# A transformer block's attention kernel: q ahead of k and v in the prologue, another bank for block 1's turned keys, and another model for the order of the work

**Trace summary.** One profiled execution on the slowest core, in us unless ns is written; L12 is line 12 of the kernel. 1 busy time (PEld: TensorE's weight loads), 2 busy tenths in 40 slices (PEclk: granted clock), 3 DMA queues, 4 the chain that ended last, 5 costly groups with the idle time before them and its releaser, 6 DMA issues.

```text
span 98.6 us, 2709 instructions; the slowest of 8 cores (95.4 to 98.6 us)
## 1 busy us (share of the span) xinstructions
PE 87.0 (88%) x1083; PEld 53.9 (55%) x1083; DVE 70.5 (71%) x158; ACT 56.2 (57%) x134; POOL 15.9 (16%) x56
## 2 busy tenths in 40 slices
PE   5939998998796997998799999899989999897890
PEld 5839986977594643453344444334534444255780
DVE  4236397977962989999999899998997550515641
ACT  3226253387235660959219873989687999990020
POOL 6600870052213111000100101001001020000200
PEclk9999999999999999999999999999999999999999
DMA  1970000001111200000000000000000000001001
GB/s 12 230 225 16 0 7 0 3 0 66 55 67 60 70 16 2 1 4 0 10 2 0 0 7 2 2 0 7 0 2 0 7 2 0 0 7 53 0 3 53
DMA packets 2140, 2.44 MB, mean 25 GB/s; under 512 B 464, under 2 KB 1744, under 8 KB 2128
## 3 DMA queue, kind: packets, MB, share of 16 engines
q1 hardware_dynamic: 1820, 1.81, 6.2%
q10 hardware_dynamic: 308, 0.46, 1.9%
HBM read 1.19 MB, written 0.26 MB: 15 GB/s over the span
## 4 chain that ended last, share of the span: by engine, by line
PE 61%; DVE 23%; DMA 6%; issue 3%; ACT 2%; ACTq 1%; DVEq 0%
PE o_ps L804 16%; DVE mx L1132 12%; PE st L783 7%; PE s1p L755 7%; DMA x_sb<-in_x 6%; PE st L594 5%; DVE mx_late L1132 4%; PE o_ps L610 4%; PE misc L700 3%; PE s1p L783 2%; PE s1p L760 2%; ACT probs L950 1%; PE misc L783 1%; DVE x_sb L1025 1%; ACTq L920 1%
## 5 line engine op out<-in xcount | busy, mean ns | idle before, releaser
L1132 DVE TENSOR_REDUCE mx<-s1p 128x2 f32<-128x1024 f32 (+3 forms) x32 | 30.8, 1017 | 4.4 <-PE s1p L760 3.6
L950 ACT ACTIVATE probs<-st 128x512 f32<-128x512 f32 (+1 forms) x53 | 27.7, 560 | 10.8 <-PE st L786 5.8
L804 PE MATMUL o_ps<-probs,v_sb 128*32 128x256 f32 (+3 forms) x384 | 23.1, 334 | 0.6 <-DVE o_turned L1153 0.4
L755 PE MATMUL s1p<-k_sb,q_sb 64*128 64x512 bf16 (+3 forms) x88 | 15.7, 332 | 2.0 <-DVE mx L1132 1.4
L783 PE MATMUL st<-q_sb,k_sb 64*128 64x512 bf16 (+3 forms) x60 | 15.1, 327 | 0.4 <-ACT probs L950 0.3
L804 PEld LDWEIGHTS o_ps<-probs,v_sb 128*32 128x32 f32 x384 | 8.6, 108 | 9.3 <-ACT probs L950 4.6
L594 PE MATMUL st<-ones 128*128 128x128 bf16 x154 | 12.4, 244 | 1.1 <-DVE ones L1145 1.1
L1132 DVE TENSOR_REDUCE mx_late<-s1p 128x2 f32<-128x1024 f32 (+3 forms) x16 | 12.2, 810 | 0.1
L594 PEld LDWEIGHTS st<-ones 128*128 128x128 bf16 x154 | 11.0, 112 | 1.8 <-DVE ones L1145 1.1
L755 PEld LDWEIGHTS s1p<-k_sb,q_sb 64*128 64x128 bf16 x88 | 5.1, 93 | 8.2 <-issue 3.8
L783 PEld LDWEIGHTS st<-q_sb,k_sb 64*128 64x128 bf16 x60 | 4.9, 93 | 7.9 <-ACT probs L950 4.4
(11 more groups left out here) (149 smaller groups left out, 118.8 us busy)
## 6 DMA issues: line engine op xcount, KB each, us to landing
x_sb<-in_x SPq DMA_DIRECT2D x2, 256.0 KB, 6.0
q_sb<-q_parts SPq DMA_DIRECT2D x8, 64.0 KB
first_sb<-in_first ACTq DMA_DIRECT2D x1, 256.0 KB, 5.7
q_sb<-q_parts SPq DMA_DIRECT2D x8, 32.0 KB
out<-out_sb SPq DMA_DIRECT2D x2, 128.0 KB, 1.7
second_sb<-in_second SPq DMA_DIRECT2D x1, 201.0 KB, 6.6
third_sb<-in_third ACTq DMA_DIRECT2D x1, 192.0 KB, 6.6
q_sb<-mT SPq DMA_DIRECT2D x7, 4.0 KB
```

Of the source, the lines that this page charges most:

```text
L755: last = mm(s1p[n % 2][:, at:at + width], q_rows(u)[half(f), i % BSTEPS, :], k_sb[half(f), lo:lo + width], start=True, stop=own >= width)
L804: last = mm(o_ps[32 * h:32 * h + 32, QT * first:BLK_OWN], v_sb[:, j, :], pr, start=(e == 0 and n == 0), stop=(e == len(S2[c]) - 1 and n == ...
L950: nc.scalar.activation(probs[:, s % PROBS, f, 0:width], st_bank[item[2]][:, 0:width], ACT.Exp, scale=SCALE).then_inc(exp_done, 1)
L1132: last = v.tensor_reduce(dst[:, :, i % BSTEPS], s1p[n % 2][:, :].rearrange("p (f w) -> p f w", f=PAIRS)[:, :, off:off + width], axis=AX.X, ...
```

**Timings so far.**

| | before |
|---|---|
| median of 3 runs | 100.71 us (100.7 to 100.8) |
| profiled execution, its own time | 100.74 us |
| span of its slowest core | 98.6 us (cores 95.4 to 98.6) |
| TensorE matmul busy | 87.0 us (88%) |
| VectorE busy | 70.5 us (71%) |
| ScalarE busy | 56.2 us (57%) |
| GpSimd busy | 15.9 us (16%) |
| granted TensorE clock | 1.0 on every core |

**Computes.**

```python
def attn(x):                       # 16 heads of 8; k and v are shared by all heads
    latent = x @ Wc_down           # 128 -> 64
    q = (latent @ Wq_up).reshape(Bsz, Tlen, 16, 8)
    k, v = split(latent @ Wkv_up)  # 8 + 8
    att = jnp.einsum('bthd,bsd->bhts', q, k) / np.sqrt(8)
    att = softmax(where(causal, att, -inf))
    return jnp.einsum('bhts,bsd->bthd', att, v).reshape(Bsz, Tlen, C) @ Wc_proj

def ffn(x):
    return jnp.real(ifft(fft(x) @ w)) + bias

x = x + 0.5 * ffn(layernorm(x))
x = x + attn(layernorm(x))
x = x + 0.5 * ffn(layernorm(x))
```

**Change tried.** In the prologue, the product q0 of the first unit and its cast on ScalarE (q_top) come ahead of the second block's statistics and of the product for k and v; the q product and q_less come ahead of the casts of k and v, and several casts are in another order. The turned keys of block 1 are written to `misc`, the bank of the small jobs, in place of `o_ps`, and no longer wait for the copy of v out of `o_ps`; the first value products and their fills wait for that copy in place of the turned keys. The first group of fills has 44 in place of 34, the others are changed too. In `Plan`, the two row halves with a time each and the cost of turning between shapes are gone: every product is added to one time of TensorE, and a first-sweep item no longer takes one half ahead of the other. The constants that say how the engines stand at the end of the prologue are changed.

```diff
--- before.py
+++ after.py
@@ -97,15 +97,14 @@
 ACT_TOOK = {"ln3g": .6, "z3T": .3, "mT": .2}
 POOL_TOOK = {"max": .6}
 HAND, EXP_TOOK, END_TOOK, MAX_TOOK = .3, .055, .2, 2
-TURN_IN, TURN_OUT = .1, .11
-GUARD_ST, FIRST_READ, FIRST_MAX = .1, (-3.1, -2.4, -1.2), 2.7
-FIRST_BUSY = {"act": 2.55, "dve": .85, "pool": 3.1}
-Q_AT, Q1_AT, KEYS_AT = 1.3, 7.0, 1.0
+GUARD_ST, FIRST_READ, FIRST_MAX = .1, (-2.65, -1.95, -.75), 2.6
+FIRST_BUSY = {"act": 2.8, "dve": 1.0, "pool": 3.4}
+Q_AT, Q1_AT, KEYS_AT = 1.5, 6.9, 1.1
 LEAD = 3
 ST_BANKS = 4
 MISC_BANK = 6
 FILL = 128
-FILLS = 34, 6, 6, 28, 12, 2, 34, 8, 6
+FILLS = 44, 6, 6, 28, 5, 10, 10, 6, 8, 4
 FILL_TOOK, WARM, WARM_FIRST, WARM_END = FILL / 2400, .4, .9, .6
 
 
@@ -117,14 +116,14 @@
             ("job", "zT", 1), ("do", "w4", 0), ("post", "zT", 1), ("do", "w5", 0), ("job", "ffn", 1),
             ("post", "ffn", 0), ("do", "ln2a", 0), ("do", "ln2g", 0), ("do", "w6", 0),
             ("fill", FILLS[3]), ("do", "ln2b", 0), ("job", "z2T", 0), ("post", "z2T", 0), ("fill_side", FILLS[4]),
-            ("post", "ffn", 1), ("do", "ln2a", 1), ("do", "ln2g", 1), ("do", "ln2d", 1),
-            ("job", "kv", 0), ("fill", FILLS[5]), ("job", "q0", 0), ("post", "kv", 0), ("act", "q_top", 0),
-            ("job", "q", 0), ("act", "q_cast", 0), ("dve", "q_less", 0), ("job", "kT", 0), ("post", "kT", 0),
-            ("dve", "q_rest", 0), ("act", "q_next", 0), ("dve", "ln2n", 0), ("act", "ln2n", 2), ("act", "ln2n", 3),
-            ("dve", "q_first", 0), ("act", "q_cast_rest", 0), ("pool", "q_last", 0), ("fill", FILLS[6]),
-            ("s1", 0, None), ("s1", 1, None), ("job", "z2T", 1), ("post", "z2T", 1), ("s1", 2, None), ("max", 0),
-            ("fill", FILLS[7]), ("job", "q", 1), ("act", "q_cast", 1), ("job", "kv", 1), ("fill", FILLS[8]),
-            ("job", "mT", 0), ("dve", "q_rest", 1), ("post", "mT", 0), ("post", "kv", 1), ("act", "q_cast_rest", 1),
+            ("job", "q0", 0), ("act", "q_top", 0), ("post", "ffn", 1), ("do", "ln2a", 1), ("do", "ln2g", 1),
+            ("do", "ln2d", 1), ("job", "kv", 0), ("job", "q", 0), ("dve", "q_less", 0), ("act", "q_next", 0),
+            ("post", "kv", 0), ("act", "q_cast", 0), ("fill", FILLS[5]), ("job", "kT", 0), ("post", "kT", 0),
+            ("dve", "q_first", 0), ("dve", "ln2n", 0), ("act", "ln2n", 2), ("act", "ln2n", 3), ("dve", "q_rest", 0),
+            ("act", "q_cast_rest", 0), ("pool", "q_last", 0), ("fill", FILLS[6]),
+            ("s1", 0), ("s1", 1), ("fill", FILLS[7]), ("job", "z2T", 1), ("post", "z2T", 1), ("fill", FILLS[8]),
+            ("s1", 2), ("max", 0), ("job", "q", 1), ("act", "q_cast", 1), ("job", "kv", 1), ("fill", FILLS[9]),
+            ("job", "mT", 0), ("post", "mT", 0), ("dve", "q_rest", 1), ("post", "kv", 1), ("act", "q_cast_rest", 1),
             ("pool", "q_last", 1)]
 
 
@@ -143,36 +142,19 @@
         self.q_at, self.k_at, self.v_at = {0: Q_AT, 1: Q1_AT}, {0: 0.0}, {}
         self.max_at, self.taken_at = {0: FIRST_MAX}, {}
         self.turned = [0, 0]
-        self.half, self.shape = [0.0, 0.0], "rows"
         self.st_last = {}
         self.at(KEYS_AT, self.turn_keys)
 
     def turn_keys(self):
 
         self.items.append(("job", "kT", 1))
-        self.whole(.35)
+        self.pe += .35
         self.items.append(("post", "kT", 1))
         ready = max(FIRST_BUSY["act"] - .6, self.pe + HAND) + .7
-        self.k_at[1] = self.v_at[0] = self.v_at[1] = ready
+        self.k_at[1] = self.v_at[0] = self.v_at[1] = self.misc_at = ready
 
     def at(self, when, what):
         self.events.append((when, next(self.order), what))
-
-    def whole(self, took):
-
-        start = max(self.pe, *self.half) + (TURN_OUT if self.shape == "strips" else 0.0)
-        self.shape = "rows"
-        self.pe = start + took
-        self.half = [self.pe, self.pe]
-
-    def in_rows(self, f, columns, pieces, after=0.0):
-
-        if self.shape == "strips":
-            self.pe, self.shape = self.pe + TURN_OUT, "rows"
-        start = max(self.pe, self.half[f], after)
-        self.half[f] = start + columns / 2400 + .01 * pieces
-        self.pe = start + (columns / 2400 if pieces > 1 else 0.0) * .8
-        return self.half[f]
 
     def on(self, engine, ready, took):
         if engine == "dve":
@@ -212,7 +194,7 @@
         self.jobs.remove(entry)
         _, _, name, key, after = entry
         self.items.append(("job", name, key))
-        self.whole(PE_TOOK[name])
+        self.pe += PE_TOOK[name]
         self.misc_at = 1e9
 
         def post():
@@ -238,20 +220,10 @@
         n = self.n_s1
         u, t = SLOT[n]
         slot = S1[UNITS[u][0]][t]
+        self.items.append(("s1", n))
         own = sum(lo <= P * i < lo + width for i, lo, width, _ in slot)
-        columns, pieces = s1_width(slot) + P * own, len(slot) + own
-        if max(self.half) > self.pe + .05 and abs(self.half[0] - self.half[1]) > .05:
-            first = self.half.index(min(self.half))
-            self.items.append(("s1", n, first))
-            self.in_rows(first, columns, pieces)
-            self.in_rows(1 - first, columns, pieces)
-        else:
-            self.items.append(("s1", n, None))
-            at = self.pe
-            self.in_rows(0, columns, pieces)
-            self.pe, self.shape = at, "rows"
-            self.in_rows(1, columns, pieces)
-        self.red_end.append(self.on("dve", max(self.half) + HAND, .06 * len(slot) + 2 * s1_width(slot) / 960))
+        self.pe += (s1_width(slot) + P * own) / 2400 + .02
+        self.red_end.append(self.on("dve", self.pe + HAND, .06 * len(slot) + 2 * s1_width(slot) / 960))
         self.n_s1 += 1
         if SLOTS_UPTO[u] == n + 1:
             self.met(u)
@@ -299,9 +271,9 @@
         self.items.append(("st", n, bank, self.st_last.get(bank, -1)))
         self.st_last[bank] = n
         own = sum(j == BSTEPS * UNITS[u][0] + first for j, first, _ in S2[UNITS[u][0]][e])
-        done = self.in_rows(n % 2, width + P * own, len(S2[UNITS[u][0]][e]) + own)
+        self.pe += (width + P * own) / 2400 + .02
         slot = self.pv_end[s - PROBS] if s >= PROBS else 0.0
-        self.exp_end.append(self.on("act", max(done + HAND, slot + HAND), EXP_TOOK + width / 1200))
+        self.exp_end.append(self.on("act", max(self.pe + HAND, slot + HAND), EXP_TOOK + width / 1200))
         if bank == MISC_BANK:
             self.misc_at = self.exp_end[-1] + END_TOOK
         self.n_st += 1
@@ -320,9 +292,7 @@
         u, e = GROUP[s]
         c, g = UNITS[u]
         self.items.append(("pv", s))
-        start = max(self.pe, *self.half) + (TURN_IN if self.shape == "rows" else 0.0)
-        self.pe, self.shape = start + s2_width(S2[c][e]) / 2 * 4 / 2400 + .02, "strips"
-        self.half = [self.pe, self.pe]
+        self.pe += s2_width(S2[c][e]) / 2 * 4 / 2400 + .05
         self.pv_end.append(self.pe)
         self.n_pv += 1
         if GROUPS_UPTO[u] == s + 1:
@@ -521,12 +491,13 @@
 
 
         def own_bank(name, key):
-            return name in PRO_STEPS and key == 0 or name in ("zT", "ffn", "kv", "kT") or (name, key) == ("mT", 0)
+            return name in PRO_STEPS and key == 0 or name in ("zT", "ffn", "kv") or (name, key) == ("mT", 0)
 
         late = [item[1:] for item in start + plan if item[0] == "job" and not own_bank(*item[1:])]
         epi_order = [key for name, key in late if name == "proj"]
         max_order = [item[2] for item in start + plan if item[:2] == ("job", "mT")]
-        read_by = {"zT": lambda c: (zT_taken[1, c], 1), "ffn": lambda c: (x1_ready[c], 1),
+        read_by = {"kT": lambda c: (k_ready, c + 1),
+                   "zT": lambda c: (zT_taken[1, c], 1), "ffn": lambda c: (x1_ready[c], 1),
                    "z2T": lambda c: (zT_taken[2, c], 1), "q": lambda c: (q_rest_made, c + 1),
                    "mT": lambda u: (mT_ready, max_order.index(u) + 1),
                    "proj": lambda c: (x2_ready, epi_order.index(c) + 1),
@@ -605,13 +576,13 @@
                 if through:
                     pe.wait_ge(o_taken, through)
                 else:
-                    turned_keys_read()
+                    values_read()
                 for _ in range(n):
                     mm(o_ps[:, BLK_OWN:BLK_OWN + FILL], ones16[:, 0:P], ones16[:, :], start=alone, stop=alone)
 
-            def turned_keys_read():
-
-                pe.wait_ge(k_ready, BLOCKS)
+            def values_read():
+
+                pe.wait_ge(v_ready, BLOCKS)
 
             def half(f):
                 return slice(HALF * f, HALF * (f + 1))
@@ -717,9 +688,6 @@
                 elif name == "kT":
                     pe.wait_ge(ident16_ready, 1)
                     pe.wait_ge(kc_ready, key + 1)
-                    if key:
-
-                        pe.wait_ge(v_ready, key + 1)
                     for f in range(PAIRS):
                         for j in range(BSTEPS):
                             last = turn_(bank[:, :].bitcast(bf16)[half(f), j * P:(j + 1) * P],
@@ -734,7 +702,7 @@
             def eyes(f):
```

(18 more changed lines are left out.)

**Predicted.** The start of VectorE's almost unbroken score reductions, behind the prologue, was taken to set the time. Head start -1.7, fills -0.3 and one-pipe model +0.5 sum to -1.5 us: 99.2 us, range 97.6 to 101.1.

**Outcome.** The kernel now needs 5.8% less time.

The changed kernel takes 94.96 us against 100.7 us before (medians of four runs); the ratio is 0.9422, 95% interval 0.9404 to 0.9441. One of the changed kernel's four runs took 97.12 us, with a granted clock of 0.982 on its slowest core, and is not in the ratio. The profiled execution took 94.8 us, with a span of 93.1 us on its slowest core and 91.4 to 93.1 us on all of them (before: 95.4 to 98.6).

A forecast was written before the change was run, and what follows sets the result against it.

The forecast's parts named there:

- The head start: Prologue: q0 ahead of kv and block 1's keys freed from v's copy bring the second unit's sweep 1.7 us earlier.
- the forecast's 23.7 us: End of the prologue: VectorE's first reduction was to start near 23.7 us instead of 24.19, with q_rest before it.
- The ten further fills: Kernel start: ten more fills end near 6.0 us, before x lands; a sooner clock rise was counted as 0.3 us gained.
- The one-pipe model: TensorE-bound rest: score products and sweeps of different row halves would overlap less, charged as 0.5 us lost.
- The warning in the forecast: Strongest way to end slower: lost overlap of halves starves VectorE or ScalarE, 2.3 us in all, 101.3 us; slower had chance 0.20.

**Why the forecast had the right sign and a quarter of the size.**

The kernel went from 100.7 to 94.96 us, by 5.75 us; 99.2 us was forecast, with 97.6 as the lower bound. There is no single cause: the gain has four parts. Each part was put back alone. The changed kernel took 0.9422 of the time before; with the old model of TensorE, which orders the work behind the prologue, it took 0.9639, with the old prologue 0.9634, with 34 first fills 0.9623, and with the turned keys of block 1 back in o_ps, the bank of the value products, 0.9510.

The parts are sized best by stages in the traces, which agree between cores to 0.15 us for the same kernel (where the keys wait for the copy of v, to 0.6 us). Putting the model back costs 1.8 us (the largest), the prologue's list 1.3 and the bank 1.0. The early clock is the difference between the slowest cores of the two traces, up to VectorE's first sum of the feed-forward layer: 1.5 us, of which 0.1 is an x that landed earlier. Together that is 5.6 us, against 5.60 us by which the last transposition came earlier (85.12 against 90.72 us). The quickest cores, whose first sums came at 8.8 us before and 8.7 us in the changed kernel, bear this out without the clock's part: 95.4 against 91.4 us, 4.0 us, where the other three come to 4.1. The whole times are a coarser measure: the four medians add up to 6.0 us and the four ratios to 7.2 us.

**The head start, forecast as 1.7 us: right in mechanism, a little small.** The claim was that q_first, the finished q of the first unit, and not the turned keys of block 0, held the first sweep, and that block 1's keys waited for the copy of v behind ScalarE's DMA. Both held: before, the sweep started at 23.62 us, behind q_first (23.54) and not the keys (22.14), and in the changed kernel at 20.84, behind the keys (20.79), with q_first at 20.27. From VectorE's first sum the reduction of the fourth slot, the first of the second unit, came after 17.42 us in place of 19.62: 2.2 us. The first reduction came 11.33 us after that sum, where the forecast's 23.7 us meant 11.7. The forecast had put the copy of block 0's keys off by 0.56 us, from 22.14 to 22.7; from the first sum it moved by 0.14 us only (10.32 us against 10.18), and this is the term that was too large by 0.4 us. The bank was worth 1.0 us: with the keys in o_ps, ScalarE copied v only when its DMA was issued, which took 1.09 to 1.24 us; the keys' turn began 0.8 us later, and TensorE's sweep behind it then waited 0.26 us for a DMA of q (on the core whose timeline was read).

**The ten further fills, forecast as 0.3 us: right in mechanism, five times too small.** The trace of before showed it: on the slowest core TensorE paused 1.57 us after the 34 fills, and everything up to 10 us ran at 1.2 GHz (four turns of x in 1.09 us, six fills in 0.85 us), while on another core, with x 0.9 us earlier, the same products took 0.63 and 0.50 us. With 44 fills the slowest core's first sum came 1.49 us sooner. The step that failed was to look at one core only and to take "if the clock rises sooner" for a side matter. The time is that of the slowest core, and the slowest core of before was slow for this reason: the three cores above 97.5 us were those on which the six fills took 0.85 us; on the other five, at 95.4 to 96.3 us, they took 0.50. Putting 34 fills back shows it less cleanly. That kernel scattered from 94.31 to 97.21 us; the execution of 94.31 us was the traced one and had no such core, so the cause of the three longer runs (96.13 us and more) is not shown. Nor are 44 fills a sure cure: of the 24 runs of the six kernels that have them, three were over 1 us above the fastest of their kernel. In one of these x landed at 6.56 us on one core, the turns took 1.09 us and the six fills 0.84, and that core ended 1.4 us after the next. The Trainium skill, "TensorE: Matmul & The Clock Gate", section "What's actually happening", says that the array gets 1.2 or 2.4 GHz depending on how busy the engine has been recently. The trace agrees with the two levels (products of 128 columns 0.107 and 0.056 us apart). That activity raises the level is seen on the changed kernel's slowest core, where it rose during the fills; but the moment differed between cores that had run the same fills.

**The one-pipe model, forecast as a cost of 0.5 us: wrong in sign, by 2.3 us. This is the step that failed most.** The thought was that products on different row halves overlap, so a model that adds them all up would order them worse. It also took the length of all that follows the head start as given, but for this 0.5 us; measured, that part became 1.9 us shorter. With only the old model put back, the stretch from the fourth slot to the last row maxima took 43.32 us in place of 42.47 (before: 43.42), and from there to the last transposition 15.71 in place of 14.76 (before: 15.72). So the changed constants of the model account for about 0.1 us. The split of a sweep item into one half and then the other, which was to use the overlap, did nothing at all: without it the two stages took 43.31 and 15.72 us. What the models do differently is in two other places.

- Fills. A model that lets halves overlap sees TensorE idle more often and puts more fills there: 121 in place of 106. Cut to 107 (a quarter of the idle time that the model sees filled, in place of 0.4), with order and splits unchanged, the first of the two stages fell from 43.32 to 42.57 us. The old model's gaps were partly not there, and 14 fills of 0.056 us each stood ahead of products that VectorE waited for.
- Order. With the number of fills about equal, the second stage stayed at 15.72 us against 14.76. The old order has issued 52 score items (one half of a group each) and 23 value groups ahead of the last sweep item, the new one 54 and 24. Behind the last maxima VectorE no longer limits, and TensorE is busy over nine tenths of the time, so what is left there is paid in full: its busy time in that stage is 14.73 against 13.62 us. The score products account for it: 28 of them in 4.59 us, 14 pairs of 0.33 us on average, against 30 in 5.82 us. The further pair has 512 columns, and such a pair took 0.39 us, so 15 pairs would be 4.98. By this estimate 0.4 us is the number and 0.8 us is pairs that do not run together. The model that was made to use the overlap of the halves ordered the items so that some of it was lost; the simple one takes a group's two halves at once, and they overlap by themselves. Number and pairing were not tried apart on the chip.

The warning in the forecast, that losing the overlap starves VectorE and gives 101.3 us, which is above its own range, points the wrong way too: beside one wait of 1.1 us that both have, VectorE waited 1.5 us for sweeps with the old model and 0.3 us with the new one.

**What to carry to other kernels.**

Before costing a change at the start of an eight-core kernel, lay the first products of all cores side by side: the slowest core may be slow for a reason that the others do not have, and then a small cure there moves the whole time. A model that orders the work is judged by what it puts ahead of the stage that it will wait for and by the filler that it inserts, not by how finely it describes the engine; compare the number of fills and what is still to do when the limiting engine changes. Where an engine issues a DMA and then makes a copy, a bank that only this copy frees is held for the issue too.

**What the hardware showed that was not expected.**

- x (256 KB per block) landed between 4.0 and 6.6 us over the cores and executions. The four cores on which TensorE stayed at 1.2 GHz up to 9 or 10 us were among the later ones (5.6, 6.2, 6.4 and 6.6 us), but other cores with x as late did not stay there.
- When the clock rises differs between cores that run the same fills: 44 of them took 4.28 us on core 1 of the changed kernel, 3.88 us on core 0 and 4.88 us on core 6, where all were at the lower level. On a core with an early x the 44 fills also hold TensorE back: on core 2 of the changed kernel x was there at 4.33 us and its turns began at 5.78 us, which costs nothing as long as another core is later.
- The granted clock was given as 1.00 in stretches in which durations show the lower level.
